# A GNN, LSTM and edge-attention kernel: the last iteration picks its edge columns by matmul, and attention weights are spread as high and low rows

**Profile.** One profiled execution on the slowest core, in us unless ns is written; L12 is line 12 of the kernel. 1 busy time (PEld: TensorE's weight loads), 2 busy tenths in 40 slices (PEclk: granted clock), 3 DMA queues, 4 the chain that ended last, 5 costly groups with the idle time before them and its releaser, 6 DMA issues.

```text
span 525.0 us, 7579 instructions
## 1 busy us (share of the span) xinstructions
PE 461.2 (88%) x2512; PEld 396.9 (76%) x2512; DVE 374.7 (71%) x957; ACT 358.1 (68%) x729; POOL 92.0 (18%) x110
## 2 busy tenths in 40 slices
PE   8969999999999999998999978999879989822561
PEld 7747877899988888897977857998757889822350
DVE  3485685667876878689869766798577788971536
ACT  3352599878668988568779874777898866850403
POOL 3150241000025100004230000023330001322003
PEclk9999999999999999999999997999989988975767
DMA  7510004010012000002431000004320000433002
GB/s 245 193 44 22 21 20 120 4 38 11 13 60 78 24 2 1 0 2 65 117 103 39 2 0 1 0 23 121 100 81 1 1 0 2 122 103 96 0 1 80
DMA packets 31642, 25.67 MB, mean 49 GB/s; under 512 B 2530, under 2 KB 27492, under 8 KB 31348
## 3 DMA queue, kind: packets, MB, share of 16 engines
q1 hardware_dynamic: 30132, 21.00, 12.7%
q0 software_dynamic: 1472, 4.20, 2.8%
HBM read 16.80 MB, written 8.39 MB: 48 GB/s over the span
## 4 chain that ended last, share of the span: by engine, by line
PE 64%; DVE 15%; ACT 9%; issue 4%; DMA 4%; POOL 3%; POOLq 0%; SPq 0%; DVEq 0%; ACTq 0%
PE ps L938 12%; PE ps L939 11%; PE ps L940 11%; PE ps L983 6%; PE ps L987 6%; PE ps L984 6%; ACT gates L550 4%; PE ps L1077 2%; DVE stats L807 2%; PE ps L1117 2%; DMA x_in<-x 1%; PE ps L1110 1%; PE ps L1125 1%; DVE res L930 1%; PE ps L1096 1%
## 5 line engine op out<-in xcount | busy, mean ns | idle before, releaser
L550 ACT ACTIVATE gates<-ps,lbias 128x256 f32<-128x256 f32 (+3 forms) x312 | 160.5, 569 | 34.2 <-PE ps L987 33.2
L514 POOL TENSOR_TENSOR rstd<-rstd,half_c 128x4 f32<-128x4 f32 x32 | 34.1, 1066 | 297.3 <-DVE rstd L813 297.3
L938 PE MATMUL ps<-h_t,wl_s 128*128 128x256 f32 (+3 forms) x240 | 81.4, 339 | 2.4 <-DVE h_t L864 1.5
L940 PE MATMUL ps<-h_t,wl_s 128*128 128x256 f32 (+3 forms) x240 | 79.7, 332 | 0.0
L939 PE MATMUL ps<-h_t,wl_s 128*128 128x256 f32 (+3 forms) x240 | 79.5, 331 | 0.0
L983 PE MATMUL ps<-rec,wl_s 128*128 128x256 f32 (+3 forms) x192 | 59.8, 317 | 4.0 <-ACT rec L640 3.1
L558 ACT ACTIVATE res<-res,shift,rstd 128x128 f32<-128x128 f32 x120 | 49.4, 484 | 16.2 <-POOL shift L519 15.9
L984 PE MATMUL ps<-rec,wl_s 128*128 128x256 f32 (+3 forms) x192 | 59.3, 315 | 0.0
L628 ACT ACTIVATE gates<-cell 128x512 f32<-128x512 f32 (+2 forms) x88 | 45.2, 525 | 16.7 <-DVE cell L762 14.6
L987 PE MATMUL ps<-rec,wl_s 128*128 128x256 f32 (+3 forms) x192 | 53.4, 319 | 3.1 <-DVE rec L800 3.1
L938 PEld LDWEIGHTS ps<-h_t,wl_s 128*128 128x128 f32 x240 | 45.7, 190 | 9.0 <-DVE h_t L864 2.1
(11 more groups left out here) (155 smaller groups left out, 1028.7 us busy)
## 6 DMA issues: line engine op xcount, KB each, us to landing
x_in<-x SPq DMA_DIRECT2D x16, 256.0 KB, 3.8
res<-x SPq DMA_DIRECT2D x16, 256.0 KB, 3.2
rows_d<-res SPq DMA_DIRECT2D x16, 256.0 KB, 2.6
out<-res SPq DMA_DIRECT2D x16, 256.0 KB, 2.6
res<-adjT SPq DMA_DIRECT2D x4, 256.0 KB, 5.9
gates<-w_ih SPq DMA_DIRECT2D x1, 1024.0 KB, 6.2
gates<-w_hh SPq DMA_DIRECT2D x1, 1024.0 KB, 8.3
res<-consts SPq DMA_DIRECT2D x1, 449.0 KB, 3.2
```

The lines of the kernel that those rows point to most:

```text
L514: pool.tensor_tensor(r, r, half_c[:, 0:1].broadcast_to([128, G]), ALU.pow).then_inc(S[done], 1)
L550: act.activation(gates[:, s, g, 0:w], gate_bank(p, t, k, i, g)[:, 0:w], ACT.Tanh if g == GG else ACT.Sigmoid, bias=lbias[:, 0, p - 1, g:g ...
L938: mm(o, l[HI], r[HI], start=start, stop=False)
L940: return mm(o, l[LO], r[HI], start=False, stop=stop)
```

**Starting point.**

| | before |
|---|---|
| median of three runs | 523.9 us |
| the profiled execution's own time | 526.83 us |
| its span in the trace | 525.0 us |
| PE, VectorE, ScalarE, GpSimd busy | 461.2, 374.7, 358.1, 92.0 us |
| chain that ended last, by engine | PE 64%, DVE 15%, ACT 9%, issue 4%, DMA 4%, POOL 3% |
| GpSimd subtraction 128x512 into an fp32r tile (L503), mean | 1311 ns |
| ScalarE copy 128x512 from PSUM into an fp32r tile (L651) | 0.60 us |

**Task.**

```python
# x: 16 x 512 x 128.  L0: two graph convolutions, then LSTMs over windows of 1 to 4 tokens.
x = layernorm(x + L0(x, adj, ...))                    # x1
# L1, for each batch; 256 edges src -> dst among 512 nodes, 4 heads
Xq, Xv = H @ W_lin.T, H @ W_val.T
e = einsum('behd,hd->beh', leaky_relu(Xq[:, src] + Xq[:, dst], 0.2), a) + log(A0[src, dst] + 1e-8)
attn = exp(e - segment_max(e, src)[src]);  attn = attn / segment_sum(attn, src)[src]
Y = segment_sum(attn[..., None] * Xv[:, dst], src)
x = layernorm(x + Y @ W_out.T)                        # x + L1(x)
```

**Modification.** In the last iteration x1 is split in place of being stored and gathered: ScalarE rounds each chunk (XH), GpSimd or VectorE makes the low part (XL), VectorE builds 0/1/2 matrices `pick` that select source plus destination and destination (SG), and TensorE multiplies (GM0 to GM2 for the first three chunks, GX for the last). The output of that iteration starts in PSUM with x1 times the identity, and the statistics and the scaling read PSUM. In all iterations AB takes the weights as high rows 0 to 15 and low rows 32 to 47 of one fp32r operand. Start-up gets two small loads, three copies and two matmuls more. The five job lists are written anew for the whole kernel (not shown; the ends are).

```diff
+                elif kind == "GM":
+                    c = int(at)
+                    pe.wait_ge(S["picked"], N["picked"][at, i])
+                    pe.wait_ge(S["x1_high"], N["x1_high"][at, i])
+                    pe.wait_ge(S["x1_low"], N["x1_low"][at, i])
+                    for b in range(G):
+                        pick_edges(c, b, i)
+                elif kind == "GX" and i == last:
+                    b = int(at)
+                    pe.wait_ge(S["picked"], N["picked"]["3", i])
+                    pe.wait_ge(S["x1_rest"], b // 2 + 1)
+                    pick_edges(3, b, i).then_inc(S["gx_full"], 1)
...
+            def pick_edges(c, b, i):
+                for hl in (HI, LO):
+                    ins = mm(bank(("GM", "0", i), b), x1_s[:, hl, c, b * D:(b + 1) * D], pick[:, c, :],
+                             start=(c == 0 and hl == HI), stop=(c == 3 and hl == LO))
+                return ins
...
 # PE, AB
-                        m = mm(bank(job)[:, b * E:(b + 1) * E], eall[:, 2 * k + b, :], sm[:, 0, :],
+                        m = mm(bank(job)[:, b * E:(b + 1) * E], eall[:, 2 * k + b, :], attn[:, :],
                                start=True, stop=True)
 # PE, O
+                    if i == last:
+                        for hl in (HI, LO):
+                            mm(bank(job), ident_r[:, :], x1_s[:, hl, c, :], start=(hl == HI), stop=False)
                     pe.wait_ge(S["mw_ready"], 2 * i + 2)
 # POOL
+                elif kind == "XL":
+                    c = int(at)
+                    pool.wait_ge(S["x1_high"], N["x1_high"][at, i])
+                    pool.tensor_tensor(x1_s[:, LO, c, :].rearrange("p (b d) -> p b d", b=G), res[:, :, c, :],
+                                       per_batch(x1_s[:, HI, c, :]).bitcast(f32), ALU.subtract)\
+                        .then_inc(S["x1_low"], 1)
 # DVE, SCB
-                    TT(s0, s0, s2, ALU.mult).then_inc(S["attn_ready"], 1)
+                    link(TT(s0, s0, s2, ALU.mult))
...
+                    link(dve.tensor_copy(attn[0:16, :], s0))
+                    TT(attn[32:48, :], s0, attn[0:16, :].bitcast(f32), ALU.subtract).then_inc(S["attn_ready"], 1)
 # DVE, picks
+                elif kind == "SG":
+                    c = int(at)
...
+                    link(TS(pick[:, c, E:2 * E], ends[:, 1, :], node[:, c:c + 1], None, ALU.is_equal))
+                    dve.scalar_tensor_tensor(pick[:, c, 0:E], ends[:, 0, :], node[:, c:c + 1],
+                                             pick[:, c, E:2 * E].bitcast(f32), ALU.is_equal, ALU.add)\
+                        .then_inc(S["picked"], 1)
 # ends of the lists: PE, DVE, POOL
-    O1@6 O0@3 O3@1
+    GM0@1057 GM1 GM2 GX2 GX1 GX0 GX3 Q0@2 Q1@6 V1@4 V0@3 SC@5 AB1@0 AB0@1 MW1@7 MW0@2 O1@4 O0@6 O2@3 O3@5
-    D421 N1 ST1 S420 C431 R420 D420 S431 N2 ST2 C430 N0 S430 ST0 N3 ST3 A3 GS GX3 GX1 GX2 GX0 Q1 Q0 SCA SCB AB1 AB0
-    MW0 MW1 O2 VT2 O0 O1 VT0 O3 VT1 VT3 F3
+    D411 2: VT3 3: R420 C421 S420 N0 D420 ST0 S421 R421 C430 N1 D421 ST1 S430 C431 N2 S431 ST2 N3 ST3 A3 XL3 GX2 GX1
+    GX0 GX3 Q0 Q1 SCA SCB AB1 AB0 MW1 MW0 VT1 VT0 VT2 VT3 F3
-    RT2 RT0 RT1 RT3
+    RT2 RT3 RT0 RT1 1: RS2 RS0 RS1 RS3 G RT1 RT2 RT3 RT0 2: RS1 RS2 RS3 RS0 G RT0 RT1 RT2 RT3 3: RS0 RS1 XL0 RS2 XL1 RS3
+    XL2 RT1 RT0 RT2 RT3
```

More of the change, by code:

```diff
@@ L21 @@
 GATE_OF = {"i": GI, "g": GG, "f": GF, "o": GO}
-C_ID, C_MASK, C_NROW, C_IOTA, C_EDGE, C_ONES, C_EALL, C_END = (
-    0, 128, 192, 704, 960, 962, 1090, 1602)
+C_ID, C_MASK, C_NROW, C_IOTA, C_EDGE, C_ONES, C_EALL, C_NODE, C_END = (
+    0, 128, 192, 704, 960, 962, 1090, 1602, 1606)
 CHAINS = [(1, 0), (1, 1), (1, 2), (1, 3), (2, 0), (2, 1), (3, 1), (3, 0), (4, 0), (4, 1)]
@@ L92 @@
-    GX3@3 Q0@5 V0@4 3: L300@620 L311@1745 2: V1@3 Q1@2 3: L310@0671 2: SC@4 3: L321@5320 L320@6713 2: AB1@5 AB0@4 3:
-    L400@271 L401@036 2: MW0@4 MW1@2 3: L410@5713 2: O1@0 3: L411@6427 2: O0@5 O2@1 O3@3 3: L421@0462 L420@7510 N1@4
-    L431@6231 N2@7 L430@0546 N0@2 N3@3 GX3@1 GX1@7 GX2@5 GX0@0 Q1@4 Q0@6 V0@2 V1@3 SC@1 AB1@7 AB0@5 MW0@0 MW1@4 O2@2
-    O1@6 O0@3 O3@1
+    U0@0 U1@1 W@23 Z0@4 Z1@5 U2@6 Y0@7 Y1@0 U3@1 Z2@2 Z3@3 1: U0@4 0: P@5 Y3@6 H1@1 Y2@3 H0@0 H3@2 H2@7 E@51
+    L102@643 L100@027 L101@643 L103@027 1: U1@1 Z0@5 0: L200@643 L201@027 1: Z1@5 Y0@4 0: LN@1 1: U2@6 0: L210@3205
@@ new lines @@
+    L211@1742 1: Y1@6 Z2@0 U3@3 Y2@5 0: L301@714 L300@206 1: Z3@3 2: U0@1 0: L311@5470 L310@2631 1: Y3@5 0:
+    L321@4702 L320@6315 N0@4 L401@702 2: Z0@3 0: L400@165 2: U2@0 0: N1@7 N2@4 L411@2651 L410@7406 2: U1@2 0:
+    L421@5147 2: Z1@0 0: L420@3612 2: U3@5 0: L431@4073 L430@6125 1: H1@0 H0@4 H2@7 H3@3 2: Y0@1 0: N3@6 2: Z2@2 1:
+    L100@504 L101@736 L103@520 L102@471 L200@362 2: Y1@7 3: U0@4 2: Z3@3 Y2@5 3: U1@0 1: L201@176 L210@3425 0: GX0@1
+    GX3@0 GX1@6 1: L211@7342 L301@510 3: Z0@6 0: GX2@7 2: Y3@3 0: Q0@4 3: Z1@2 0: V0@1 Q1@5 1: L300@067 L311@1243 0:
@@ new lines @@
+    SC@0 1: L310@7562 3: U3@1 1: L321@4350 3: U2@7 0: AB0@6 AB1@2 V1@4 1: L320@3501 L400@674 0: MW1@2 1: L401@530 0:
+    MW0@1 1: L410@6472 0: O1@0 O2@3 1: L411@5146 0: O0@7 O3@2 1: L420@0351 L421@4672 L430@3051 N2@6 L431@4725 2:
+    H2@0 H3@3 1: N0@1 2: H1@6 1: N1@7 2: H0@4 3: Y1@2 Y0@5 2: L100@013 3: Z2@7 2: L101@641 L103@036 1: N3@2 3: Z3@4
+    2: L102@130 L200@261 L201@306 L210@1203 3: Y3@5 2: L211@4672 L301@103 3: Y2@5 1: GX0@6 GX2@4 GX1@7 GX3@2 2:
+    L300@103 L311@6415 1: Q0@0 Q1@3 2: L310@2674 1: SC@1 V1@5 2: L321@0362 L320@7451 1: V0@2 AB0@0 AB1@7 2: L400@345
@@ new lines @@
+    1: MW0@6 MW1@1 2: L401@207 L410@3456 1: O2@0 O1@7 2: L411@1234 L420@5607 1: O3@2 2: L421@1346 1: O0@0 2:
+    L430@5273 N1@1 L431@4602 N2@5 3: H0@7 H2@3 2: N3@1 3: H3@6 2: N0@4 3: H1@0 L100@527 L102@134 L101@605 L103@271
+    L200@340 L201@526 2: GX3@1 GX2@7 GX0@3 GX1@4 3: L210@5026 L211@1453 L301@072 2: Q0@6 Q1@4 V1@1 V0@5 3: L300@370
+    L311@2416 2: SC@7 3: L310@0354 L321@2160 2: AB1@7 AB0@3 3: L320@5162 L400@043 L401@715 2: MW0@6 MW1@2 3:
+    L410@4017 2: O0@3 O2@5 O1@2 3: L411@4601 L420@7324 2: O3@6 3: L421@0175 N0@2 L430@6431 N1@0 L431@7526 N2@4 N3@3
@@ L127 @@
-    2: F0 F3 3: TC420 i431 g431 f431 o431 TC431 A1 g430 i430 f430 o430 TC430 A2 A0 GX3 GX1 GX2 GX0 Q1 Q0 V0 V1 SC
-    MW0 MW1 F2 F0 F1
+    CA0 CA1 CA2 CA3 X0 X1 W U0 X2 U1 X3 Z0 Z1 LW 1: X0 0: Y1 U2 Y0 U3 1: X1 0: Z3 Z2 1: U0 X2 0: H1 Y3 Y2 H0 H3 H2
+    i102 g102 o102 i100 g100 o100 i101 g101 TC102 TC100 TC101 o101 i103 g103 R100 o103 R101 R102 1: U1 0: TC103 1:
+    X3 Z0 0: g200 i200 R103 o200 TC200 g201 i201 R200 1: Z1 0: TC201 LN 2: X0 1: Y0 0: o201 1: U2 0: g210 R201 f210
+    i210 o210 TC210 g211 i211 R210 f211 o211 TC211 1: Y1 Z2 0: R211 2: X1 1: U3 Y2 0: g301 o301 i301 g300 i300 TC301
@@ new lines @@
+    o300 TC300 R301 1: Z3 0: R300 2: U0 X2 0: i311 g311 f311 o311 TC311 i310 g310 f310 R311 o310 TC310 1: Y3 0: R310
+    i321 g321 f321 o321 TC321 g320 R321 f320 i320 o320 g401 i401 o401 TC320 TC401 g400 o400 i400 R320 TC400 A0 2: U2
+    3: X0 0: g411 i411 f411 o411 g410 i410 f410 2: Z0 0: TC411 A1 TC410 o410 2: X3 U1 0: g421 i421 f421 A2 TC421 2:
+    Z1 0: o421 i420 g420 f420 o420 TC420 2: U3 3: X1 0: g431 i431 f431 o431 TC431 g430 i430 f430 o430 TC430 1: H1 H0
+    H2 H3 2: Y0 1: i100 2: Z2 1: g100 o100 i101 TC100 g101 o101 R100 g103 TC101 0: A3 1: R101 g102 i102 i200 i103
@@ new lines @@
+    TC102 o103 TC103 2: Y1 1: o102 R103 3: X2 1: R102 3: U0 1: g200 2: Z3 1: o200 TC200 2: Y2 3: X3 1: R200 3: U1 1:
+    i201 o201 g201 TC201 i210 g210 f210 R201 o210 0: GX0 1: TC210 0: GX3 GX1 1: R210 i211 g211 f211 o211 TC211 g301
+    i301 o301 0: GX2 3: Z0 1: TC301 R211 0: Q0 2: Y3 1: R301 0: V0 3: Z1 0: Q1 1: i300 o300 g300 TC300 g311 i311
+    R300 f311 o311 TC311 g310 i310 f310 R311 0: SC 1: TC310 3: U3 1: o310 i321 g321 f321 o321 3: U2 1: TC321 R310 0:
+    V1 1: R321 g320 i320 f320 o320 i400 TC320 o400 g400 0: MW1 1: R320 TC400 o401 g401 0: MW0 1: i401 TC401 g410
@@ new lines @@
+    i410 f410 o410 TC410 i411 g411 f411 o411 TC411 0: F2 1: g420 i420 f420 o420 TC420 g421 i421 f421 o421 0: F3 1:
+    TC421 0: F0 1: f430 g430 i430 o430 0: F1 1: g431 TC430 i431 f431 o431 TC431 A2 2: H2 H3 H1 1: A0 2: H0 1: A1 2:
+    g100 i100 3: Y1 2: o100 i101 g101 TC100 o101 TC101 g103 R100 i103 o103 R101 i102 g102 o102 TC103 TC102 g200 o200
+    i200 R102 R103 TC200 3: Y0 1: A3 2: g201 i201 R200 3: Z3 2: TC201 o201 3: Z2 2: g210 R201 i210 f210 o210 TC210
+    3: Y3 2: R210 g211 i211 f211 o211 TC211 i301 g301 o301 R211 TC301 1: GX0 GX2 GX3 2: R301 3: Y2 2: i300 g300 o300
@@ new lines @@
+    1: GX1 2: i311 TC300 g311 f311 R300 o311 1: Q0 2: TC311 1: Q1 2: R311 g310 i310 f310 o310 TC310 R310 1: V1 SC 2:
+    o321 i321 i320 g321 g320 f320 f321 o320 1: V0 2: TC321 TC320 R321 R320 i400 g400 o400 1: MW0 2: TC400 1: MW1 2:
+    g401 o401 i401 TC401 i410 g410 f410 o410 TC410 g411 i411 f411 o411 TC411 g420 1: F1 2: f420 i420 o420 1: F2 2:
+    TC420 g421 i421 f421 o421 TC421 1: F3 2: g430 i430 f430 o430 TC430 1: F0 2: g431 i431 f431 o431 A1 TC431 3: H0
```

(153 more changed lines are left out.)

79 lines of the change are left out of this document (6 added, 73 removed).

**Forecast.** TensorE was taken to set the pace until about 460 us, then one serial chain in the last iteration. Gains of 9 + 1 + 1.7 + 2.5 + 2 = 16.2 us lead from 523.9 to 508.0 us, between 502.5 and 514.0.

**Effect.** The kernel now needs 3.1% less time.

| | before | after |
|---|---|---|
| median | 523.78 us (4 runs) | 508.12 us (505.43 to 509.25, 4 runs) |
| ratio to before, 95% interval | | 0.9688 [0.9643, 0.9733] |
| the profiled execution's own time | 526.83 us | 505.43 us |
| its span | 525.0 us | 503.6 us |
| PE, VectorE, ScalarE, GpSimd busy | 461.2, 374.7, 358.1, 92.0 us | 453.4, 383.8, 355.6, 93.2 us |

The kernel is 15.7 us faster, 3.1%. So stages are compared here from a starting event inside the last iteration, and not by where they lie in the span.

What follows compares the result with a forecast made beforehand.

Steps and rivals of the forecast that it cites:

- The main mechanism: Last iteration's attention is one serial chain; its gather, 16.1 us from last scaling to first query matmul, gets shorter.
- picking stage: Last iteration, where the gather was: first query matmul 7 us after the last scaling in place of 16.1, 9 us gained.
- earlier iterations: Body: three spreadings free about 2 us of TensorE each, VectorE gets extra load; net 2 us gained.
- the serial sum: Last scaling to query matmul: rounding about 1 us, GpSimd's wait 1.3, 14 matmuls 3.2 to 6.0, splits 0.69 each.
- The clock: Last iteration: TensorE no longer idles through the gather, so nine following matmuls may run at full clock; 1 us gained.
- The spreading in the last iteration: Four rounded passes under 1 us replace eight fp32 ones of 3.76, after two 0.42 us VectorE steps; 1.7 us gained.
- The output: Four additions of 0.70 us leave VectorE's chain, TensorE's two extra matmuls per chunk fit beneath the statistics; 2.5 us gained.

**Why the prediction was right, and where its terms were off.**

The forecast was 508.0 us, between 502.5 and 514.0, and the kernel took 508.1. The main mechanism held, but the term of the picking stage was 1.6 us too low and that of the earlier iterations about 2 us too high. That the sum lands within 0.2 us of the median is luck: these two nearly cancel.

**Main cause: the DRAM round trip left the last iteration's chain.** With the store, the indirect gather, the addition and the transposes put back alone, the kernel took 519.9 us, 11.8 us more than the changed kernel's 508.1 (10 us by the ratios to the kernel before). With nothing but the new job lists the kernel before took 524.7 us, 0.9989 of the time before [0.9965, 1.0014], so the order of the work is no measurable part of it. In the traces the stretch from the start of the last scaling to the first query matmul fell from 17.2 to 6.7 us, and with the DRAM path back it was 17.1 us.

**The picking stage (predicted 9 us gained; measured 10.6): mis-sized.** The forecast put the first query matmul 7 us after the end of the last scaling of x1; it came 4.6 us after it. The failed step is the serial sum: scaling, then GpSimd's low part of chunk 2 (the third of four chunks of 128 tokens), then eight matmuls for that chunk. In the trace GpSimd's part (464.67 to 465.96 us) ran beside the last scaling (464.68 to 466.80), and chunk 2's matmuls began at 466.11, before the scaling was over. And all of them ran at the higher clock, 16 in 3.91 us, where the forecast allowed for either level.

Running beside each other had a price that the forecast did not name. The last scaling took 2.12 us, where before it took 1.12. One of its four instructions took 1358 ns and the others 333 to 334:

```profile
L864 DVE TENSOR_SCALAR res<-res,mv,rstd x4: 333/334/1358, 464.7 to 466.5; 128x128 f32<-128x128 f32 x4
```

It is the one that started with GpSimd's 1.29 us subtraction. The Trainium skill, page "SBUF — State Buffer", section "Who interferes with whom", says that a tensor_scalar of VectorE in a two-port mode and a GpSimd instruction exclude each other, the later of the two waiting for the whole of the other; the trace agrees, with 1.0 us lost: GpSimd ended at 465.96 us, and the second of the four instructions started at 466.0. The rule of the Trainium skill, in the same section, that a VectorE instruction with two inputs in SBUF contends too with a GpSimd instruction that reads SBUF fits the 1.04 us that a product of 128x256 took beside another such subtraction, 0.42 us without one.

**The clock (predicted 1 us; measured 1.5 in the query, value and score stage): right in kind, somewhat low.** Before, TensorE was granted 0.50 over the first nine query and value matmuls, after, 1.00 over all twelve. With the DRAM path in place, 70 dummy matmuls that kept TensorE busy during the DMAs brought the kernel from 519.9 to 517.6 us (the intervals of their ratios overlap; the traces show 2.4 us). About 1.4 us of that is the query-to-scores stage (6.54 to 5.10 us) and 1.0 us the transposes and splits before it. The clock is thus some 2.4 us of the 12.0 us gained between the scaling and the end of the scores; the other 9.6 us are the length of the DMA chain itself, less that of the picking that took its place. The Trainium skill, page "TensorE: Matmul & The Clock Gate", section "What's actually happening", holds that the lower clock is the default and that activity lifts it; the trace agrees: 0.50 granted through the idle DMA wait, 1.00 with the dummies.

**The spreading in the last iteration (predicted 1.7 us; measured 1.6): the sum is right, its parts less so.** The forecast gave the four rounded matmuls under 1 us and the two small VectorE steps ahead of them 0.42 us each. The matmuls took 1.2 us at half clock in place of 3.76, the first product with the values could start after two of them (0.78 us), and the steps took 0.29 and 0.43 us. The second product queues behind the first. The stage took 3.00 us in place of 4.62.

**The output (predicted 2.5 us; measured 2.5): as forecast, by the traces alone.** The four additions left VectorE's chain, and TensorE's identity and selection matmuls of a chunk just fit under VectorE's statistics: from the second chunk on the selections started 1.38 to 1.40 us apart and the statistics 1.48 to 1.49.

```profile
493.58 0.88 DVE L851 BATCH_NORM_STATS2 stats<-ps 128x6 f32<-128x128 f32 x4
493.74 1.09 PE L1227 MATMUL ps<-edge_x,sel_s 128*128 128x512 f32 x4
...
495.06 0.88 DVE L851 BATCH_NORM_STATS2 stats<-ps 128x6 f32<-128x128 f32 x4
...
495.14 1.10 PE L1227 MATMUL ps<-edge_x,sel_s 128*128 128x512 f32 x4
```

In these traces it fits at the higher clock alone: with the DRAM path and 64 dummy matmuls the stage opened at half clock, the first four selection matmuls took 2.1 us, and the second statistics started 2.17 us after the first, waiting for TensorE. No kernel put this term back alone.

**The earlier iterations (predicted 2 us gained; measured near nothing): too high.** The terms of the last iteration sum to 16.1 us in the traces, and the medians differ by 15.7. The spreading seems to gain there: with fp32 put back in all iterations the kernel took 512.1 us, 4.0 us more (3.6 by the ratios), of which 1.6 are the last iteration's. But the trace of before makes it look larger than it is: it shows 2.25 to 2.80 us of TensorE for one spreading, of which high and low rows take 0.7, and the same fp32 spreading under the new lists shows 2.0, so that some 1.3 us come free each time. That some 2 us are given back is worked out by subtraction from medians that are good to 2 us at best. What gives them back stays open. VectorE, whose load the forecast named, is the candidate: ahead of the last scaling it is busy 360.9 us after and 350.3 before. Of these 10.6 us the traces give 4.2 to two conversions at start-up, 3.4 to the eight steps for the picking matrices and 2.1 to the six that split the earlier weights; none was tried alone.

**What to carry to other kernels.**

Where a stage with nothing beside it goes through DRAM only to permute or gather rows of something that lies in SBUF, a selection matrix on TensorE is worth pricing: here 32 rounded matmuls of 512 columns, half of them hidden, took the place of a 16 us chain. Here the clock was a second, smaller term; count it apart, and find it by keeping the old path and filling TensorE with dummy work. And when a chain is rebuilt from parts on several engines, ask which parts run side by side, and not only what each of them costs.

**What the runs showed of the hardware that was not expected.**

- VectorE instructions that ran beside a GpSimd subtraction of 128x512 took longer: a scaling of 128x128 1.36 us in place of 0.33, a product of 128x256 1.04 in place of 0.42. A step of 128x4 took 0.67 us in place of 0.17; it stands in the chain just ahead of the last scaling, and ended at 463.49 us, as GpSimd's subtraction did (463.47). Three such subtractions beside two additions of 128x512 (0.69 us each alone) made 4.82 us of the pair.
- After 64 dummy matmuls TensorE stood idle for 3.6 us before the transposes. The granted clock was 1.00 in the stretch from 478 to 480 us, 0.53 from 480 to 481 and 0.50 behind it, so the transposes and the query matmuls ran at half clock, as without the dummies.
- Statistics read from PSUM took 0.88 us for four, as from SBUF (0.88), but VectorE's scaling from PSUM took 1.37 us for four, from SBUF 1.12.
